# Linear stage of a four-layer kernel: mask ones in PSUM, decode steps by slice, a third slot for codes

## What was changed

The ones (`m_one`) are written to, and read by the mask product from, the PSUM bank that holds the block sums, 32 columns on; so the next block sums wait until both halves of the slice are masked. VectorE's decode passes are laid one to a slice from slice 2 on, with the last three at slice 7, and ScalarE's ramps come one slice sooner. Codes get three slots: the third is the last quarter of `v`, which holds a mask slice until the last mask sums, so the loads from unit 2 on come after those.

```diff
--- before.py
+++ after.py
@@ -209,14 +209,14 @@
 
     RAMP_0, RAMP_1, RAMP_INNER, RAMP_2, RAMP_3 = range(5)
     RAMPS, EARLY, IN_X = 5, 4, 2
-    CODES, VALUES, BELOWS, W_SLOTS = 2, STAGES, 2, 3
+    CODES, VALUES, BELOWS, W_SLOTS = 3, STAGES, 2, 3
 
     def __init__(self, nc, ctx, sems, codes, scales, stage):
         sb = lambda name, shape, dt=F32: ctx.enter_context(nc.sbuf_tensor(f"nf4_{name}", shape, dt))
         sem = lambda name: sems.enter_context(nc.semaphore(f"nf4_{name}"))
         check_bends()
         self.nc, self.codes, self.scales = nc, codes, scales
-        self.code = sb("code", [P, self.CODES, D], I32)
+        self.code = sb("code", [P, self.CODES - 1, D], I32)
         self.scale = sb("scale", [P, 2, D])
         self.values, self.below = stage[:].rearrange("p (s n) -> p s n", n=D), sb("below", [P, self.BELOWS, D])
         self.w = sb("w", [P, self.W_SLOTS, 2, D], F32R)
@@ -233,11 +233,15 @@
 
         self.x, self.v, self.psum, self.freed, self.turns = x, values, psum, freed, psum.shape[1] - 1
 
+    def code_of(self, u):
+        s = u % self.CODES
+        return self.code[:, s, :] if s < self.CODES - 1 else self.v[:, 3, :].bitcast(I32)
+
     def load(self, sp, u):
         if u >= self.CODES:
 
             sp.wait_ge(self.ramp_ready, (u - self.CODES) * self.RAMPS + self.RAMP_3)
-        sp.dma_start(self.code[:, u % self.CODES, :], self.codes[u]).then_inc(self.code_loaded[u % self.CODES], 16)
+        sp.dma_start(self.code_of(u), self.codes[u]).then_inc(self.code_loaded[u % self.CODES], 16)
         if u >= 2:
             sp.wait_ge(self.scaled, u - 1)
         for h in range(2):
@@ -258,7 +262,7 @@
                 else self.psum[:, 1 + u % self.turns, :])
 
     def ramp(self, act, u, i):
-        code, a = self.code[:, u % self.CODES, :], self.nc.scalar
+        code, a = self.code_of(u), self.nc.scalar
         if i == self.RAMP_0:
             act.wait_ge(self.code_loaded[u % self.CODES], 16 * (u // self.CODES + 1))
             if u >= self.VALUES:
@@ -336,7 +340,9 @@
     RAMPS, EARLY, IN_X = weights.RAMPS, weights.EARLY, weights.IN_X
     HALVES = 2
 
-    RAMPS_UNTIL = (0, 0, 0, 0, 3, 5, 8, 10, 10)
+    RAMPS_UNTIL = (0, 0, 0, 3, 5, 8, 10, 10, 10)
+
+    DECODE_STEPS = {2: 1, 3: 1, 4: 1, 5: 1, 6: 1, 7: 3}
     ramps_at = lambda k: [divmod(n, RAMPS) for n in range(RAMPS_UNTIL[k], RAMPS_UNTIL[k + 1])]
     unit_after = {1: 0, 4: 1}
     WARM = (10, 24)
@@ -361,7 +367,6 @@
             x_raw = fb("x_raw", [P, X_RAW, SEQ])
             same = fb("same", [P, P])
             m_sum = fb("m_sum", [P, 2, BLK])
-            m_one = fb("m_one", [P, 2, BLK])
         inter = sb("inter", [P, 2, CH, SEQ], F32R)
         act_g = sb("act_g", [P, SEQ])
         prod = sb("prod", [P, SEQ])
@@ -374,6 +379,7 @@
         turned = lambda t: y_tile(t).rearrange("p (k t) -> p k t", t=P)
 
         pm = psum[:, 2 * TILES - 1, 0:BLK]
+        m_one = psum[:, 2 * TILES - 1, BLK:2 * BLK]
         ps = psum[:, 0:2, :]
         ramps = psum[:, 2:2 * TILES, :].rearrange("p (r h) n -> p r (h n)", h=2)
         bank = lambda j: ramps[:, j % TURNED_EARLY // 2, j % 2 * BANK:(j % 2 + 1) * BANK].rearrange("p (t c) -> p t c", c=P)
@@ -420,6 +426,8 @@
                         sp.dma_start(w_raw[:, k % RAW, :], weight[k]).then_inc(w_loaded[k % RAW], 16)
                     if k in unit_after:
                         weights.load(sp, unit_after[k])
+
+                sp.wait_ge(sums_ready, KT)
                 for u in range(IN_X, UNITS):
                     weights.load(sp, u)
 
@@ -544,7 +552,7 @@
 
                     blocks = slice(h * BANK // BLK, (h + 1) * BANK // BLK)
                     w3 = w_raw[:, k % RAW, h * BANK:(h + 1) * BANK].rearrange("p (b c) -> p b c", c=BLK)
-                    m = v.tensor_tensor(w3, w3, m_one[:, k % 2, blocks].unsqueeze(2).to_broadcast([P, BANK // BLK, BLK]), ALU.mult)
+                    m = v.tensor_tensor(w3, w3, m_one[:, blocks].unsqueeze(2).to_broadcast([P, BANK // BLK, BLK]), ALU.mult)
                     if k // (KT // HALVES) != h:
                         m.then_inc(w_masked, 1)
                         return
@@ -555,7 +563,7 @@
 
                 def mask_weight(k):
                     dve.wait_ge(blocks_ready, k + 1)
-                    v.tensor_scalar(m_one[:, k % 2, :], pm, 0.0, None, ALU.is_gt).then_inc(ones_ready, 1)
+                    v.tensor_scalar(m_one, pm, 0.0, None, ALU.is_gt).then_inc(ones_ready, 1)
                     dve.wait_ge(ones_ready, k + 1)
                     dve.wait_ge(w_loaded[k % RAW], (k // RAW + 1) * 16)
                     for h in range(HALVES):
@@ -565,18 +573,16 @@
                     dve.wait_ge(x1_hi, t + 1)
                     v.tensor_tensor(tile(LO, t), turned(t), tile(HI, t).bitcast(F32), ALU.subtract).then_inc(x1_lo, 1)
 
+                decoding = iter([(step, u) for u in range(IN_X) for step in
+                                 (weights.join_above, weights.join_below, weights.join, weights.apply_scale)])
                 mask_sums(0)
                 for k in range(KT):
                     mask_weight(k)
                     if k + 1 < KT:
                         mask_sums(k + 1)
-                    for u, i in ramps_at(k):
-                        if i == weights.RAMP_1:
-                            weights.join_above(dve, u)
-                        if i == weights.RAMP_3:
-                            weights.join_below(dve, u)
-                            weights.join(dve, u)
-                            weights.apply_scale(dve, u)
+                    for _ in range(DECODE_STEPS.get(k, 0)):
+                        step, u = next(decoding)
+                        step(dve, u)
                 for t in range(2):
                     dve.wait_ge(y_ready, t + 1)
                     ln_y.begin(t, y_tile(t))
@@ -692,7 +698,7 @@
 
                     pe.wait_ge(sums_ready, k + 1)
                     if k:
-                        pe.wait_ge(ones_ready, k)
+                        pe.wait_ge(w_masked, HALVES * k)
                     nc.tensor.matmul(pm, same[:], m_sum[:, k % 2, :], start=True, stop=True).then_inc(blocks_ready, 1)
 
                 def linear(t, h, kt, passes=LINEAR_PASSES):
@@ -757,7 +763,7 @@
                     for h in range(HALVES):
                         slice_half(h, kt)
 
-                pe.wait_ge(ones_ready, KT)
+                pe.wait_ge(w_masked, HALVES * KT)
                 for kt in range(DEFERRED[0]):
                     linear(TILES - 1, 1, kt)
                 pe.wait_ge(x_lo, KT)
```

## The program it belongs to

```python
def _L0_attn_ref(data, weight, mask):                      # the linear stage
    block_mask = mask.reshape(nb, 32, kb, 32).astype(jnp.float32).sum(axis=(1, 3)) > 0
    elem_mask = jnp.repeat(jnp.repeat(block_mask, 32, axis=0), 32, axis=1)
    return jnp.einsum('bsk,nk->bsn', data, weight * elem_mask.astype(weight.dtype))

def _L0_ffn_ref(x, gate_codes, gate_scales, ...):          # dequant_nf4: NF4[codes] * scales, blocks of 64
    inter = _silu(x @ Wg.T) * (x @ Wu.T)
    return inter @ Wd.T

x = _layernorm(x + _L0_attn_ref(x, L0_attn_weight, L0_attn_mask))
x = _layernorm(x + _L0_ffn_ref(x, ...))                    # 4-bit weights, 2752 wide
x = _layernorm(x + _L1_attn_ref(x, wq, wk, wv, wo))        # rotary, causal, 32 heads
x = _layernorm(x + _L1_ffn_ref(x, W, b, Wq, Wk, A, Bm))    # experts of low rank
```

## The kernel as it stood

| what | value |
| --- | --- |
| median of 3 runs, lowest, highest | 768.61, 756.33, 816.14 us |
| profiled execution | 762.91 us, span of its slowest core (5) 761.2 us |
| spans of the 8 cores | 741.1 to 761.2 us |
| busy share of the span | PE 90%, PEld 75%, DVE 73%, ACT 60%, POOL 54% |
| core 5, granted clock at 30:40, 40:50, 50:60, 60:70 us | 1.00, 0.98, 0.85, 0.83 |
| core 5, granted clock at 70:80, 80:90, 90:100, 100:120 us | 0.82, 0.86, 0.97, 1.00 |
| core 5, PE busy at 40:50, 50:60, 60:70 us | 5.69, 8.94, 4.01 of 10 us each |

### Profiler output for the unedited kernel

The page is one execution under the profiler, slowest core; times in us unless marked ns, Lnnn a source line. Parts: engine busy times, 40 slices in busy tenths (PEclk is TensorE's granted clock), DMA queues, the critical chain, the costliest instruction groups (busy, mean ns, idle before and its releaser), DMA issues. The chain is left out here.

```text
span 761.2 us, 10199 instructions; the slowest of 8 cores (741.1 to 761.2 us)
## 1 busy us (share of the span) xinstructions
PE 684.1 (90%) x3844; PEld 571.1 (75%) x3844; DVE 557.5 (73%) x735; ACT 456.0 (60%) x566; POOL 408.5 (54%) x279
## 2 busy tenths in 40 slices
PE   7976798999999999999999998999696999895895
PEld 6855687878778887878888888989585876574784
DVE  2685779978899998989889885139677565647655
ACT  1444499978799988988888843323222433543511
POOL 3656067867868876877556563178568222220110
PEclk9998999999999999999999999999989899999798
DMA  7952047776867768777767843047975960325301
GB/s 219 306 193 83 1 133 201 193 172 186 191 178 195 190 186 174 194 186 183 190 180 187 201 139 112 2 173 198 276 205 157 268 142 7 106 76 201 126 20 55
DMA packets 36835, 121.55 MB, mean 160 GB/s; under 512 B 5521, under 2 KB 7857, under 8 KB 34482
## 3 DMA queue, kind: packets, MB, share of 16 engines
q1 hardware_dynamic: 36434, 120.09, 57.7%
q10 hardware_dynamic: 352, 0.82, 0.4%
HBM read 113.51 MB, written 7.34 MB: 159 GB/s over the span
## 5 line engine op out<-in xcount | busy, mean ns | idle before, releaser
L733 PE MATMUL l_ps<-xT,nf_w 128*128 128x512 f32 (+1 forms) x1080 | 238.8, 382 | 13.6 <-DVE l_prod L611 6.9
L733 PEld LDWEIGHTS l_ps<-xT,nf_w 128*128 128x128 f32 x1080 | 196.9, 190 | 55.3 <-issue 10.0
L319 POOL TENSOR_TENSOR nf_w<-stage,nf_w 128x1024 fp32r<-128x1024 f32 x65 | 156.3, 2405 | 5.2
L317 POOL CAST nf_w<-stage 128x1024 fp32r<-128x1024 f32 x65 | 68.5, 1054 | 110.9 <-DVE stage L310 110.8
L289 ACT ACTIVATE l_ps<-nf_code 128x1024 f32<-128x1024 int32 x122 | 119.4, 1010 | 0.0
L809 PE MATMUL l_ps<-l_inter,nf_w 128*128 128x512 f32 x462 | 105.3, 390 | 1.3 <-DVE l_prod L611 1.2
L809 PEld LDWEIGHTS l_ps<-l_inter,nf_w 128*128 128x128 f32 x462 | 86.6, 188 | 20.0 <-issue 1.6
L298 DVE SCALAR_TENSOR_TENSOR l_ps<-nf_below,l_ps 128x1024 f32<-128x1024 f32 x61 | 74.7, 1225 | 23.9 <-ACT l_ps L289 23.6
L289 ACT ACTIVATE stage<-nf_code 128x1024 f32<-128x1024 int32 x65 | 68.5, 1054 | 36.6 <-DMA nf_code<-in_codes 36.1
L918 POOL TENSOR_TENSOR wide<-stage,wide 128x1024 fp32r<-128x1024 f32 x24 | 58.8, 2472 | 55.5 <-ACT wide L913 47.3
L304 DVE SCALAR_TENSOR_TENSOR l_ps<-stage,l_ps 128x1024 f32<-128x1024 f32 x61 | 75.0, 1229 | 6.4
(11 more groups left out here) (157 smaller groups left out, 971.9 us busy)
## 6 DMA issues: line engine op xcount, KB each, us to landing
nf_code<-in_codes SPq DMA_DIRECT2D x65, 512.0 KB, 5.3
nf_scale<-in_scales SPq DMA_DIRECT2D x130, 256.0 KB, 4.4
stage<-in_qkv_w SPq DMA_DIRECT2D x12, 1024.0 KB, 6.7
l_k<-between_k SPq DMA_DIRECT2D x24, 256.0 KB, 6.5
v<-in_attn_mask SPq DMA_DIRECT2D x8, 512.0 KB, 15.0
between_k<-o_rows SPq DMA_DIRECT2D x16, 256.0 KB, 2.8
stage<-in_o_w SPq DMA_DIRECT2D x8, 512.0 KB, 5.9
stage<-in_lin_w SPq DMA_DIRECT2D x8, 512.0 KB, 5.0
```

The source lines that it names most:

```text
L317: self.nc.gpsimd.tensor_copy(slot[:, HI, :], self.value(u)).then_inc(self.w_hi, 1)
L319: self.nc.gpsimd.tensor_tensor(slot[:, LO, :], self.value(u), slot[:, HI, :].bitcast(F32), ALU.subtract).then_inc(self.w_lo, 1)
L733: mm = nc.tensor.matmul(ps[:, m, tokens], nf_w[:, u % weights.W_SLOTS, wa, kt * P:(kt + 1) * P], xT[:, wb, kt, tokens], start=(kt == 0 and ...
```

## Timing with the edit

The kernel after took 750.81 us in the median of 10 runs (745.83 to 819.79), the kernel before 767.3 us in 10 (754.86 to 816.14). The profiled execution took 749.41 us, span 747.7 us on its slowest core, again core 5.

The account below looks back on a forecast made before the run. TensorE was taken to pace the linear stage while fed, at 5.06 us a slice. Gains of 8.3 + 1.2 + 1.8 + 1.5 = 12.8 us from about 760 us gave the stated 748 us, range 738 to 762.

Parts of the forecast that it names:

- The linear stage, forecast 9.5 us: Linear stage: its end comes 10.8 - 2.5 = 8.3 us earlier by idle time, and 1.2 us more by one slow slice.
- 10.8 us of holes: Linear stage: TensorE runs dry where VectorE's four decode passes stand between two slices' masks, 10.8 us in the rows together.
- 2.5 us of slips: Linear stage: estimated loss over four slices, from passes slowed beside GpSimd and first-unit passes waiting for ScalarE's ramps.
- a slow slice: Linear stage: one slice took 6.22 us for the same 21 matmuls at granted clock 0.85; 1.2 us to be won.
- the new readers of the PSUM bank: Linear stage: they cost nothing by themselves, as the next block sums come a whole slice after the masks they wait for.
- TensorE's clock after the stage: After the linear stage: if the clock stays up until the layer norm, 10 us at 0.82 give back 1.8 us.
- The third code slot: Decode loop: it lets ScalarE start sooner; VectorE waited 23.9 us there, mostly hidden behind TensorE, worth perhaps 1.5 us.
- One decode pass per slice: Linear stage: a pass of 1.23 us brings VectorE's 3.74 us per slice to 4.97, just inside TensorE's 5.06.
- Unit 2's late code load: Loaded only after the last mask sums, unit 2's codes were said to have a whole slice to land.
- the feared 7 us a slice: Linear stage: VectorE paces all eight slices at 7 us or more, about 772 us; a slower kernel was given 0.04.
- all cores would gain alike: Whole kernel: all eight cores show the same holes, so the slowest should gain as much.

## Looking back

### Why the gain was a third smaller than forecast

The change made the kernel faster by 1.1% (0.9889, 0.9847 to 0.993), about 8.4 us of 760. The forecast was a gain of 12.8 us and 748 us; the median of 750.81 lies inside its range of 738 to 762. That the time came so near is in part luck. The forecast took its 12.8 us from a base of 760 us, which gives 747.2 and not 748; the ratio and the 749.4 us of the kernel after (mean of the seven runs behind the ratio) put that base at about 758. So a base and a rounding that were too high hid part of a gain that was too large.

**The main cause of what was measured.** The linear stage hardly runs dry any more. In the mean of the cores TensorE's waits within the stage, up to the last slice's products, fell from 11.9 to 3.4 us in all, and the last slice's products begin at 39.72 instead of 49.97 us after the first matmul. Two parts of the change make this. With the new order of ramps and decode passes alone these products begin 6.10 us earlier than before; with the ones in PSUM alone, 4.31 us; with both, 10.17. At unit 0's first product of the next stage it is 4.38, 4.50 and 7.83 us, and 8.21 with the whole change.

**The linear stage, forecast 9.5 us.** It was to come from 10.8 us of holes, less 2.5 us of slips, and 1.2 us of a slow slice. Measured 10.25 us. The size was right and the reason half right. The forecast gave all of it to the spread decode passes and said that the new readers of the PSUM bank cost nothing. They don't cost, they save. A mask product takes 923 ns in the mean in the kernel before (core 5), 1,043 ns with the new order and the ones in SBUF (core 0), and 683 ns with the ones in PSUM (core 5). With both inputs in SBUF it is held while GpSimd's subtraction runs. The row to see it in stood in the trace of before: two products of 0.69 us that take 2.39 us. The first of the holes, 1.52 us, stood behind such a pair (2.40 us) and a single decode pass, not behind four.

**The step that failed: TensorE's clock after the stage, forecast 1.8 us to the good.** The forecast had the clock stay up until the layer norm and give back 10 x 0.18 us. From the last slice's products to unit 0's first product it took 21.29 us instead of 19.25: 2.04 us lost in place of 1.8 us won. TensorE's part did get shorter: the 33 matmuls of the last group took 7.76 us on core 5 and 10.27 before. But TensorE doesn't set this stretch. It falls into three parts (us, means of the eight cores):

| kernel | last slice's products to first transposes | first transposes to last statistics | last statistics to unit 0's first product |
| --- | --- | --- | --- |
| before | 10.30 | 4.76 | 4.18 |
| after | 11.19 | 5.91 | 4.18 |
| ones in PSUM alone, old order | 10.11 | 4.76 | 4.18 |
| after, unit 1's last passes behind the first moments | 7.93 | 8.11 | 4.17 |
| after, seven product groups ahead of the transposes | 11.54 | 3.31 | 4.18 |

The first part lost 0.89 us to VectorE. Three decode passes of unit 1 stood between the last mask and the first statistics, which so began 2.84 us after the last slice's products on core 5, hardly sooner than the 2.93 of before; and GpSimd's split of that unit then held a step of the moments on 128 x 2 elements for 2.22 us. With those passes moved behind the moments, the last step of the moments came 6.47 us after the last slice's products began, against 9.73 in the changed kernel. With the old order of the passes, and the ones in PSUM alone, the whole stretch took 19.06 us, so it is the new order that costs here.

The second part lost 1.15 us to the clock. TensorE, through early, stood idle for 3.5 to 3.6 us on six of the eight cores, and on five of these it ran at a lower granted clock behind the hole: on core 5, 0.70 from 70 to 75 us, eight transposes in 1.91 us and three matmuls in 1.63. On the sixth, core 4, the granted clock was 1.00 behind a hole of 3.58 us, the same instructions took 1.09 and 0.94 us, and nothing was lost. With seven instead of four of the deferred product groups ahead of the transposes the whole stretch took 19.02 us; of the 2.27 us gained, 1.15 us are the clock and 1.45 us the products that no longer stand behind the transposes, less 0.35 us at the start. The two repairs were not tried together, so it stays open whether their gains add up.

In "TensorE: Matmul & The Clock Gate", section "What's actually happening", the Trainium skill states that activity releases the throttle and idling brings it back, at 1.2 GHz against 2.4. The trace agrees on five of the six cores with the hole, as three matmuls took 1.63 us behind it on core 5 and 0.94 us where it was filled; core 4 shows that not every hole of 3.6 us brings the lower clock.

**The third code slot, forecast 1.5 us.** No gain was seen: the decode loop took 334.91 us with it, 334.12 with two slots, 334.45 before, where the cores of one run spread by 2 to 3 us. The forecast read VectorE's 23.9 us of waiting in the loop as if a slot would free it. It didn't look at what the code load itself waits for. The loads are issued in order, and the code load stands behind a scale load that waits for VectorE to finish an earlier unit, 55 times and 198.6 us with three slots as 55 times and 195.5 us before (core 0).

**What held, and what did not.** The holes were the right place. One decode pass per slice fits, since most slices run at 5.06 us. On six cores one slice still waits 0.7 to 2.2 us for its mask sums, as the mask lands late, and the last slice waits for GpSimd's low part, 1.4 to 2.2 us on these six and 3.6 us on the other two. Unit 2's late code load cost ScalarE 1.25 us on core 5, off the path, and the feared 7 us a slice did not come. (The forecast put that case at 772 us; its own numbers, 16 us lost against 10.8 won, give 765 to 766.) That all cores would gain alike did not hold: at unit 0's first product they gained 5.5 to 10.1 us, and the slowest core 6.5. In the mean of the cores the measured terms give 10.25 - 2.04 = 8.21 us up to there; in the loop no difference is resolved, nor behind it (313.9 us before and 311.0 after, with a spread of some 4 us over the cores). The runs as a whole say 8.4 with an interval of 5 to 12. Of the 4.4 us that are missing to 12.8, the clock term is 3.8 and the code slot 1.5, less 0.75 us that the linear stage gave beyond its forecast.

### What to carry to other kernels

When a stage that feeds a serial piece (a layer norm, a softmax) gets shorter, count again who is ready at its entry: work that used to end before the piece may now fall into it, and an engine kept fast may only wait longer and then run at a lower clock. Before counting on another buffer, read in the queue's own waits what the load waits for; where loads are issued in order it may be the transfer ahead. And where a VectorE instruction's mean is above its shortest, look at what GpSimd does beside it, and whether one of the two inputs can come from PSUM.

### What the runs showed of the hardware

- A VectorE instruction with two inputs in SBUF can last almost as long as the GpSimd instruction beside it, however small it is: a step on 128 x 2 elements took 2.22 us beside a GpSimd subtraction of 2.37 us and 0.16 us elsewhere, while the step just ahead of it with one tensor input took 0.17.
- The same mask product of 128 x 512 takes 0.68 us whether its ones come from PSUM or, with GpSimd quiet, from SBUF; the PSUM operand by itself costs nothing here.
- TensorE's granted clock fell behind a hole of 2.15 us (21 matmuls in 6.62 us, core 5) and behind holes of 3.54 to 3.57 us on five cores, but was 1.00 behind one of 3.58 us (eight transposes in 1.09 us, core 4) and behind holes of 0.73 us (core 0), 1.57 us (16 transposes in 2.19) and 1.41 us (33 matmuls in 7.76). The length of the hole alone does not tell.
- With the core's 16 DMA engines busy from 15 to 40 us (a share of 0.99), a mask slice landed late enough to leave VectorE idle for 2.24 us and TensorE for 2.15 us.
